# Second expert layer with two weight buffers, a binary tree over thirteen widths, and weights held still in the second product

## The edit

A new function replaces the expert stage of the second layer; the first layer keeps the old one. The widths become thirteen, in steps of 16 up to 288, and the level is found with a binary tree of tests. Two pairs of weight buffers are used in turn: both weights of the next expert are asked for once the first of sixteen steps of the first product is over, and both of the first expert in the router's stage. In the second product W2 blocks are held still and the hidden columns move, w at a time; VectorE adds the bias by partition, and TensorE turns the result back, which VectorE copies out. The loop over experts holds two of them, and two more stand behind it. The hidden columns lie in the space of the old gather buffer, the gathered rows in the first W1 buffer.

```diff
-WIDTHS = (128, 160, 192, 240, 288, 400)
+WIDTHS = tuple(range(128, 289, 16)) + (336, 400)
...
-                for i, w in enumerate(WIDTHS[:-1]):
-                    step(ts(over[:, i, :], pp[0:1, 0, 128:128 + E], w + 0.5, None, ALU.is_ge), f"over{i}")
-                step(dve.tensor_reduce(level[:], over[:].rearrange("p i e -> p e i"), AX.X, ALU.add), "level")
+                step(dve.tensor_reduce(level[:], over[:], AX.X, ALU.add), "level")
...
+def by_level(eng, level, lo, hi, counters, body):
+    if hi - lo == 1:
+        for s, at in counters:
+            s.next = at
+        body(WIDTHS[lo])
+        return
+    mid = (lo + hi) // 2
+    with eng.If(level < mid):
+        by_level(eng, level, lo, mid, counters, body)
+    with eng.Else():
+        by_level(eng, level, mid, hi, counters, body)
...
+def stage_pair_experts(nc, I, G, slots, out):
...
+        HT = space[:, 0:KF * cap].rearrange("p (k n) -> p k n", k=KF)
+        YT = space[:, KF * cap:(KF + KD) * cap].rearrange("p (k n) -> p k n", k=KD)
+        XET = G.XT[:].rearrange("p k n -> p (k n)")[:, 0:KD * cap].rearrange("p (k n) -> p k n", k=KD)
+        got = slots[0].W1[0:T].rearrange("p k f -> p (k f)").rearrange("p (n b d) -> p n b d", n=top, b=B)
...
+            def load_weights(e, slot):
+                sp.dma_start(slot.W1[:], w1[e].rearrange("o (k p) f -> p (o k) f", p=128)).then_inc(slot.s_w1, 16)
+                sp.dma_start(slot.W2[:], w2[e].rearrange("o (k p) f -> p (o k) f", p=128)).then_inc(slot.s_w2, 16)
...
+            def next_ones(e, slot, rows=True):
+                sp.wait_ge(*P("h0", e))
+                load_weights(bass.ds(e + 1, 1), slot)
+                if rows:
+                    sp.wait_ge(*PT(f"t{KD - 1}", e + 1))
+                    load_rows(bass.ds(e + 2, 1))
+            with sp.Fori(0, (E - 2) // 2) as i:
+                for u in range(2):
+                    next_ones(2 * i + u, slots[1 - u])
+            next_ones(E - 2, slots[1], rows=False)
...
+                def rows(w):
+                    dve.wait_ge(*V("b2", e))
+                    for m in range(KD):
+                        dve.wait_ge(*P(f"y{m}", e))
+                        dve.tensor_scalar(YT[:, m, 0:w], py[:, m % 2, 0:w], b2e[:, m:m + 1], None,
+                                          ALU.add).then_inc(*V.done(f"y{m}"))
+                    dve.wait_ge(s_free, e + 1)
+                    dve.wait_ge(*P("z", e))
+                    for n, r in blocks(w):
+                        ins = dve.tensor_copy(Y[0:r, n, :], row_bank(n)[0:r, :])
+                    ins.then_inc(*V.done("z"))
+                by_level(dve, level_of(dve, e), 0, len(WIDTHS), [(V, V.next)], rows)
...
+                def hidden(w):
+                    act.wait_ge(*A("b1", e))
+                    for f in range(KF):
+                        act.wait_ge(*P(f"h{f}", e))
+                        act.activation(HT[:, f, 0:w], ph[:, f % 4, 0:w], ACT.Gelu, bias=b1e[:, f:f + 1]).then_inc(*A.done(f"h{f}"))
+                by_level(act, level_of(act, e), 0, len(WIDTHS), [(A, A.next)], hidden)
...
+            def expert(i, e, slot, last=False):
+                W1, W2 = slot.W1, slot.W2
+                def products(w):
+                    pe.wait_ge(*AT(f"t{KD - 1}", e))
+                    pe.wait_ge(slot.s_w1, 16 * i + 16)
+                    for f in range(KF):
+                        if f == 2:
+                            pe.wait_ge(*V("z", e - 1))
+                        if f >= 4:
+                            pe.wait_ge(*A(f"h{f - 4}", e))
+                        for k in range(KD):
+                            ins = pe.matmul(ph[:, f % 4, 0:w], W1[:, k, f * 128:(f + 1) * 128], XET[:, k, 0:w],
+                                            start=k == 0, stop=k == KD - 1)
+                        ins.then_inc(*P.done(f"h{f}"))
+                    if not last:
+                        turn_rows(e + 1)
+                    pe.wait_ge(slot.s_w2, 16 * i + 16)
+                    pe.wait_ge(*A(f"h{KF - 1}", e))
+                    for m in range(KD):
+                        pe.wait_ge(*(V(f"y{m - 2}", e) if m >= 2 else V("z", e - 1)))
+                        for f in range(KF):
+                            ins = pe.matmul(py[:, m % 2, 0:w], W2[:, f, m * 128:(m + 1) * 128], HT[:, f, 0:w],
+                                            start=f == 0, stop=f == KF - 1)
+                        ins.then_inc(*P.done(f"y{m}"))
+                    pe.wait_ge(*V(f"y{KD - 2}", e))
+                    for n, r in blocks(w):
+                        for m in range(KD):
+                            if n == 0 and m == KD - 1:
+                                pe.wait_ge(*V(f"y{KD - 1}", e))
+                            ins = pe.transpose(row_bank(n)[0:r, m * 128:(m + 1) * 128], YT[:, m, n * 128:n * 128 + r], G.ident[:])
+                    ins.then_inc(*P.done("z"))
+                by_level(pe, level_of(pe, e), 0, len(WIDTHS), [(P, P.next), (PT, PT.next)], products)
+            turn_rows(0)
+            with pe.Fori(0, E // 2 - 1) as i:
+                for u, slot in enumerate(slots):
+                    expert(i, 2 * i + u, slot)
+            for u, slot in enumerate(slots):
+                expert(E // 2 - 1, E - 2 + u, slot, last=u == 1)
...
+                pool.sem_inc(s_free, 1)
+            for b in range(B):
+                for n in range(top):
+                    pool.indirect_dma_start(got[:, n, b, :], None, ye[:, :],
                                             bass.IndirectOffsetOnAxis(ap=G.slot[:, n, b:b + 1], axis=0)).then_inc(s_g[b], 16)
...
-                slot = Slot(Core(nc, part, "slot2"))
-                loads = [(slot.W1, I["e1_w1"][0], slot.s_w1), (slot.W2, I["e1_w2"][0], slot.s_w2)]
-                stage_router(nc, I, G, 2, I["Wg"], I["zero8"], CAP1, G.xe1, False, loads[:1])
-                stage_experts(nc, I, G, 2, ACT.Gelu, I["e1_w1"], I["e1_b1"], I["e1_w2"], I["e1_b2"], CAP1, G.xe1, G.ye1,
-                              [slot], WIDTHS, loads[1:], out)
+                slots = [Slot(Core(nc, part, f"slot{n}")) for n in (2, 3)]
+                loads = [(slots[0].W1, I["e1_w1"][0], slots[0].s_w1), (slots[0].W2, I["e1_w2"][0], slots[0].s_w2)]
+                stage_router(nc, I, G, 2, I["Wg"], I["zero8"], CAP1, G.xe1, False, loads)
+                stage_pair_experts(nc, I, G, slots, out)
...
-        "pair": np.kron(np.eye(2), np.ones((DH1, DH1))), "zero8": np.zeros(E),
+        "steps": np.array(WIDTHS[:-1]) + 0.5, "pair": np.kron(np.eye(2), np.ones((DH1, DH1))), "zero8": np.zeros(E),
-        "e1_b2": x["L1_ffn_b2"],
+        "e1_b2": x["L1_ffn_b2"].reshape(E, KD, 128).transpose(2, 0, 1),
```

More of the change, by code:

```diff
@@ L1106, in stage_router @@
         pp = c.ps("pp", [T, 2, 512])
-        over, level = c.sb("over", [1, len(WIDTHS) - 1, E]), c.sb("level", [1, E])
+        over, level = c.sb("over", [1, E, len(WIDTHS) - 1]), c.sb("level", [1, E])
+        steps = c.sb("steps", [1, len(WIDTHS) - 1])
         s_k, s_out = c.sem("consts_in"), c.sem("rows_out")
@@ L1119, in stage_router @@
         names += [f"wk{n}" for n in range(top)]
-        names += ([f"over{i}" for i in range(len(WIDTHS) - 1)] + ["level", "level_i"]) if top == 2 else []
+        names += ["over", "level", "level_i"] if top == 2 else []
         V = Steps(c.sem("vector"), names)
@@ L1135, in _ @@
             sp.dma_start(trash[:], I[f"trash{top}"]).then_inc(s_k, 16)
+            sp.dma_start(steps[:], I["steps"].rearrange("(o n) -> o n", o=1)).then_inc(s_k, 16)
             for dst, src, s_w in loads:
@@ L1158, in _ @@
                 norm_vector(dve, "", V, A, G.X, G.N, st, mv, rs)
-            dve.wait_ge(s_k, 96)
+            dve.wait_ge(s_k, 112)
             dve.wait_ge(*P("logits"))
@@ L1214, in _ @@
                 dve.wait_ge(*P("count"))
-                for i, w in enumerate(WIDTHS[:-1]):
-                    step(ts(over[:, i, :], pp[0:1, 0, 128:128 + E], w + 0.5, None, ALU.is_ge), f"over{i}")
-                step(dve.tensor_reduce(level[:], over[:].rearrange("p i e -> p e i"), AX.X, ALU.add), "level")
+                step(tt(over[:], over_d(pp[0:1, 0, 128:128 + E], len(WIDTHS) - 1), over_b(steps[:], E), ALU.is_ge), "over")
+                step(dve.tensor_reduce(level[:], over[:], AX.X, ALU.add), "level")
                 step(dve.tensor_copy(G.level[:], level[:]), "level_i")
@@ L1235, in _ @@
                 pe.wait_ge(*A(f"turned{B - 1}"))
-            pe.wait_ge(s_k, 96)
+            pe.wait_ge(s_k, 112)
             for b in range(B):
@@ L1501, in _ @@
                     pool.indirect_dma_start(got[:, b, :], None, ye[:, :],
+                                            bass.IndirectOffsetOnAxis(ap=G.slot[:, n, b:b + 1], axis=0)).then_inc(s_g[b], 16)
+def by_level(eng, level, lo, hi, counters, body):
[9 more added lines that the diff above has]
+        by_level(eng, level, mid, hi, counters, body)
@@ new lines, in stage_pair_experts, with turn_bank, row_bank, level_of @@
```

(126 more changed lines are left out.)

## What the kernel has to compute

```python
B, S, D, F, E, K = (2, 1024, 512, 2048, 8, 2)     # sizes of the weights: D, F, E; two experts a token
# gate: logits = x @ Wg, two largest, weights normalised to a sum of 1
# expert e on the tokens that chose it:
h = gelu(rows @ W1[e] + b1[e])       # [n, 512] @ [512, 2048]
y = h @ W2[e] + b2[e]                # [n, 2048] @ [2048, 512]
# x = x + the two weighted results of each token
```

## Where the time went without the edit

| what | value |
|---|---|
| time, median of 2 runs | 2317.08 us (2316.72 to 2317.44) |
| span of the profiled execution | 2323.9 us (its own time is not given apart; the two timed runs are those above) |
| TensorE busy | 1748.4 us, 75% |
| VectorE, ScalarE, GpSimd busy | 711.7, 492.0, 243.4 us |
| mean granted TensorE clock | 0.844 |
| HBM traffic | 223 MB, 96 GB/s over the span |
| second expert stage | first product starts at 1616 us, last second product ends near 2285.7 us |

### Its profile

The page is one execution under the profiler, slowest core; times in us unless marked ns, Lnnn a source line. Parts: engine busy times, 40 slices in busy tenths (PEclk is TensorE's granted clock), DMA queues, the critical chain, the costliest instruction groups (busy, mean ns, idle before and its releaser), DMA issues. The chain is left out here.

```text
span 2323.9 us, 21349 instructions
## 1 busy us (share of the span) xinstructions
PE 1748.4 (75%) x7012; PEld 1095.0 (47%) x7013; DVE 711.7 (31%) x1532; ACT 492.0 (21%) x1078; POOL 243.4 (10%) x277
## 2 busy tenths in 40 slices
PE   0786788879699975999599989952956836836863
PEld 0774666723254444777344445541533533533640
DVE  7817999565500320000145423430000000000002
ACT  1323444200021001222133334510101101101110
POOL 0003434220100001000100012202000000000003
PEclk9857888689789987999899968965978968968887
DMA  6022322000301026998220000024224224224123
GB/s 196 2 60 67 94 85 75 29 25 0 127 36 72 0 74 224 336 308 267 61 96 20 7 26 0 0 90 151 87 93 179 87 94 178 91 92 179 74 93 101
DMA packets 88681, 225.37 MB, mean 97 GB/s; under 512 B 11247, under 2 KB 24959, under 8 KB 78816
## 3 DMA queue, kind: packets, MB, share of 16 engines
q1 hardware_dynamic: 81370, 204.77, 25.5%
q0 software_dynamic: 7168, 18.45, 2.5%
HBM read 199.43 MB, written 23.76 MB: 96 GB/s over the span
## 5 line engine op out<-in xcount | busy, mean ns | idle before, releaser
L1451 PE MATMUL ffn_ph<-ffn_XET,slot_W 128*128 128x240 f32 (+3 forms) x1024 | 212.7, 373 | 223.8 <-issue 223.8
L1451 PEld LDWEIGHTS ffn_ph<-ffn_XET,slot_W 128*128 128x128 f32 x1024 | 191.7, 206 | 248.3 <-issue 232.5
L1382 DVE TENSOR_TENSOR ffn_Y<-ffn_py,ffn_b2r 128x512 f32<-128x512 f32 (+4 forms) x25 | 17.2, 690 | 951.4 <-PE ffn_py L1470 864.8
L1470 PE MATMUL ffn_py<-slot_W,ffn_HT 128*128 128x512 f32 (+3 forms) x544 | 236.1, 594 | 0.5 <-issue 0.5
L1416 ACT ACTIVATE ffn_HT<-ffn_ph,ffn_b1e 128x240 f32<-128x240 f32 (+3 forms) x128 | 56.9, 445 | 517.2 <-PE ffn_ph L1451 517.2
L1470 PEld LDWEIGHTS ffn_py<-slot_W,ffn_HT 128*128 128x128 f32 (+3 forms) x544 | 91.3, 170 | 138.7 <-issue 138.5
L1451 PEld LDWEIGHTS ffn_ph<-g_XT,slot_W 128*128 128x128 f32 x1024 | 117.8, 195 | 4.2 <-issue 4.2
L1451 PE MATMUL ffn_ph<-g_XT,slot_W 128*128 128x125 f32 x1024 | 118.0, 278 | 0.4 <-ACT g_XT L1405 0.4
L1470 PE MATMUL ffn_py<-slot_W,g_XT 128*125 128x512 f32 x256 | 111.7, 594 | 0.6 <-issue 0.5
L1075 PE MATMUL mlp_py<-slot_W,mlp_HT 128*100 128x512 f32 x256 | 111.1, 592 | 0.7 <-ACT mlp_HT L1039 0.7
L1491 POOL DMA_DIRECT2D results<-ffn_Y x16 | 10.8, 677 | 928.7 <-DVEq L1386 689.8
(11 more groups left out here) (335 smaller groups left out, 2534.8 us busy)
## 6 DMA issues: line engine op xcount, KB each, us to landing
slot_W<-in_e_w_dram SPq DMA_DIRECT2D x32, 4096.0 KB, 18.9
topk_CT<-in_ctxT_dram SPq DMA_DIRECT2D x8, 1083.0 KB, 9.5
slot_W<-in_W_dram SPq DMA_DIRECT2D x2, 4096.0 KB, 22.7
topk_CR<-in_ctx_dram SPq DMA_DIRECT2D x8, 960.0 KB
rows<-kern_zeros SPq DMA_DIRECT2D x6, 1024.0 KB
ffn_XE<-rows SPq DMA_DIRECT2D x8, 768.0 KB, 11.8
results<-ffn_Y POOLq DMA_DIRECT2D x8, 768.0 KB, 9.1
topk_Wf<-in_Wf_dram SPq DMA_DIRECT2D x8, 512.0 KB, 3.3
```

Of the source, the lines that this page charges most:

```text
L1382: dve.tensor_tensor(Y[0:r, n, :], py[0:r, n % 2, :], b2r[0:r, :], ALU.add).then_inc(*V.done(f"y{n}"))
L1451: ins = pe.matmul(ph[:, f % 4, 0:w], W1[:, k, f * 128:(f + 1) * 128], XET[:, k, 0:w], start=k == 0, stop=k == KD - 1)
L1470: ins = pe.matmul(py[0:r, n % 2, :], HT[:, f, n * 128:n * 128 + r], W2[:, f, :], start=f == 0, stop=f == KF - 1)
```

## Forecast, written ahead of the run

TensorE was taken to set the end of the second expert layer, idle a third of the time. From 2317 us, 94 less for gaps, 29 less net for products, 0 to 5 more for code fetches: about 2197 us, range 2150 to 2255.

## Measured

The kernel now needs 7.6% less time.

| | before | after |
|---|---|---|
| time, median | 2317.08 us | 2141.23 us (2137.45 and 2145.01) |
| ratio, 95% interval | | 0.9242 [0.9203, 0.9281] |
| span of the profiled execution | 2323.9 us | 2135.7 us (its own time 2137.45 us) |
| TensorE busy | 1748.4 us | 1689.2 us |
| idle ahead of the first product, 8 experts | 223.8 us | 97.9 us |

The account below looks back on a forecast made before the run.

Parts of the forecast that it names:

- That the gaps are jumps in code and not a wait for weights: Idle time before the first product: read as fetched code, about 3.4 us a jump and 10 us besides, not W1.
- That the load of W2 slows them: Gaps ahead of the first product: 10 us each put down to the 4 MB second-weight load starting with the gap.
- That a gap would take 17 us after, and the first 11: Idle time before the first product: seven gaps of 17 us and a first of 11, 130 instead of 223.8 us.
- That the second product costs as much as the first: Both products of the second expert layer: 198 us for each, 397 instead of 449 us.
- That each expert waits 1.5 us for the last bias add: End of each expert: about 1.5 us of waiting for the last bias add, 12 us added in all.
- Code starved beside the 8 MB load, 0 to 5 us: Code fetched beside the 8 MB weight loads: 0 to 5 us added to the whole time.

## Afterwards

### Why the forecast had the direction right and the size wrong

**Main cause.** TensorE was idle ahead of each expert because it had to jump through the code of the widths that weren't taken, and at each jump blocks of instructions are fetched. A jump costs 4.4 us on average: 21 jumps in 92.4 us in the changed kernel, 38 in 166.7 us in the old one once the weight load was moved out of the gap. With the tree replaced by a chain of thirteen tests, the idle time rose from 97.9 to 412.6 us (87 jumps instead of 23) and the whole to 2477.1 us in one run, so without the tree the other parts together would not have paid for the thirteen widths. In a gap of 16 jumps in that chain the trace has 31 packets of instructions of about 16 KB. That the wait is for them is inferred, from their number and from the cost of a load beside them; the profile names no cause of the wait. The Trainium skill, "Runtime: NRT & Kernel Launch", section "Instruction fetch mechanics", says that instructions are fetched ahead only in sequence, in blocks of 16 KiB, and that a taken branch out of what is held stalls for a fetch. The chain's trace agrees, with 0.51 MB in those 31 packets.

**Where the time went**, by the traces:

| part | us | shown by |
|---|---|---|
| jumps in seven gaps, 38 to 21 at 4.4 us | -75 | the price of a jump, 4.3 to 4.7 us on average in the four kernels with the load out of the gap: the changed one, with six widths, with the chain, and the old one with the load moved |
| W2 load out of these gaps | -36 | the load put back: 36 us more of idle time; moved out of the old kernel: 36 us less |
| gap ahead of the first expert, 19.8 to 5.5 us | -14 | the two traces |
| second product in the new form, at six widths, with its turning back | -32 | 236.1 to 192.4 us, 12 us added |
| thirteen widths in place of six, both products | -19 | 210.5 + 192.4 against 202.0 + 182.2 us |

The parts sum to 176 us; the traces have 178 in the stage, and the rest is the first product, 212.7 us in the old kernel where the same six widths took 210.5 in the new one. That the medians differ by 176 too is chance: the two traces differ by 188, 8 of it ahead of the code that was changed. The row of the thirteen widths isn't a net gain: with them there are 14.0 us more of idle time than with the six in the same tree, which the rows of gaps already have in them.

**Point by point:**

- *That the gaps are jumps in code and not a wait for weights: right.* With the same weights on time, the idle time went from 97.9 to 412.6 us when the tree became a chain; and with W2 loaded in the gap it grew though no product waited for W2.
- *That the load of W2 slows them: right, but by 5 us a gap, not 10.* The forecast put a line through gaps of 3 to 8 jumps, 3.4 us a jump and 10 us besides, and gave all of the 10 us to the load. With the load moved out of the old kernel's gaps they fell by 5.2 us each. A line through the seven that are left still has 3.7 us a jump and 3.9 us besides, so the load was about half of the 10 us. What the other half is isn't shown; spread over the jumps it makes 4.4 us each on average. The changed kernel's gaps have nothing besides their jumps.
- *That a gap would take 17 us after, and the first 11: the step that failed most.* Measured were 13.2 us on average and 5.5 for the first, 97.9 us in sum where 130 were forecast: 32 us. The tree was counted with 3 or 4 jumps an expert, as many as it has levels, and a loop jump for every second one: 4.3 a gap, at 3.4 us 14.6 us, which were taken as 17 without a reason given, as were the 11. In the program only a "no" is a jump, each body ends with a single jump to the end of the tree, and a gap has 3.0 jumps at 4.4 us. Two errors partly cancel, by luck: 4.3 jumps at the measured price would have been 19 us.
- *That the second product costs as much as the first: the second step that failed, 16 us.* It was priced at the first product's time for a width, 198 us, and took 182.2. The first product begins behind a gap: in the expert that was read closely 4 us at a granted clock of 0.50 (the 1.2 GHz level) and 2 us at 0.81, then 1.00 (2.4 GHz). The second product runs at 1.00 all the way in all eight: at 240 columns 26.19 us against 28.54 for the first product of the same expert. The 2.35 us between them are what the lower clock takes, about 4 x 0.50 + 2 x 0.19 = 2.4 us. The old second product's own row, 236.1 us for 544 passes of 512 columns or 0.848 ns a column, would have given 180.5 us for 128 x 1664 columns. The Trainium skill, "TensorE: Matmul & The Clock Gate", section "What's actually happening", has the same two levels, half when idle and full when busy; the windows here agree.
- *That each expert waits 1.5 us for the last bias add: wrong, 10 us in sum.* TensorE turns back three blocks of the parts that are ready first, and waits 0.15 to 0.27 us; 1.6 us in all.
- *Code starved beside the 8 MB load, 0 to 5 us: didn't happen.* The first product ran through 364 GB/s without a gap.

Together: 32 + 16 + 10 + 2.5 us too much, 4 us too little for the first product (202.0 where 198 were forecast); that is 56 us, the distance from 2197 to 2141. That it fits to a microsecond is luck, for the two runs of the changed kernel are 7.6 us apart.

**What stays open:** how the 4.4 us of a jump divide. In the gap of 16 jumps the packets of instructions take 4.2% of the time of 16 DMA engines, by which one packet takes its engine about 1.7 us (an estimate: 0.042 x 16 x 77.1 us over 31 packets). Whether the two packets of a jump come side by side or in turn, and what the rest of the wait is, wasn't tried; nor why the first gap, with 2 jumps, was 5.5 us in the changed kernel and 8.6 us with the load put back into the later gaps, 8.7 us with the six widths. The 8 us ahead of the changed code aren't explained.

### What to carry to other kernels

A body that is chosen at run time costs its jumps: count on each path the taken jumps in, out and around the loop, price one from a gap in the trace, and only then decide how many variants to write out; here seven more widths saved 18.7 us of products and cost 14.0 us of idle time. Start big loads where an engine runs straight code, not where it jumps: moving one load gave 35 us to the old kernel at no cost in memory. Price a product from a row that runs in the same conditions, since a product behind a gap carries the slow clock of its start in its mean.

### What was not expected of the hardware

A jump of TensorE over a body cost 4.3 to 4.7 us on average in four kernels, also with the DMA queues nearly empty (77.15 us for 16 jumps at 17 GB/s). Each 16 KB packet of instructions takes its DMA engine about 1.7 us by the estimate above, where 32 KB at the 364 GB/s of the weight loads would be through in 0.09 us. A 4 MB load beside these fetches (393 GB/s at its height in one gap, 283 on average in another) added 3 to 7 us to a gap, and no more to one of 8 jumps (5.4 us) than to one of 3 (5.0 to 6.9 us).
